# Expert rows of a routed layer rounded up to 128 instead of 256, two experts to a tile

### What does this kernel compute?

```python
h = tokenizer(x)                          # 16 signals of 4000 samples -> 16 x 250 tokens of 256
h = h + attention(layernorm(h))
x = layernorm(h)
probs = softmax(x @ router_w + router_b)  # 4000 tokens, E = 8 experts
topv, topi = top_k(probs, 2)
gates = sum(one_hot(topi, E) * topv[..., None], axis=-2)
out = zeros_like(x)
for e in range(E):                        # w1[e]: 256 x 1024, w2[e]: 1024 x 256
    a = gelu(x @ w1[e] + b1[e])
    out = out + gates[..., e:e + 1] * (a @ w2[e] + b2[e])
h = h + out
```

### Which lines change?

A block of rows of one expert is now 128 rows, and regions are padded to 128. 70 such halves are enough, and 35 tiles of two halves each are run; each half has its own entry in the table, and its own expert for w1, b1, gate, b2 and w2. In `up` the weights of a half are loaded and multiplied with its 128 rows, so a tile has 96 matmuls in place of 48; `down` had its two halves of 128 rows apart already. ScalarE applies gelu to 128 columns at a time. GpSimd keeps two targets, and waits for each earlier addition ahead of the next. Some buffers of the attention stage now share memory, because the table is longer.

```diff
-ROWS = 256
-RP = ROWS // 128
+ROWS = 128
+RP = 2
+WIDE = RP * ROWS
 REGION = 4256
 NTILE = (NTOK * TOPK + E * (ROWS - 1)) // ROWS
 PW = 272
-NTAB = NTILE + 2
+NPAIR = (NTILE + 1) // 2
+NTAB = RP * NPAIR
...
-                queue.dma_start(rows[bass.ds(at, ROWS), :].rearrange("(t p) w -> p t w", p=128),
-                                padding).then_inc(padded, 16)
+                queue.dma_start(rows[bass.ds(at, ROWS), :], padding).then_inc(padded, 16)
...
-        LOOPED = (NTILE - 2) // 2
-
-        def hidden(j, n=1):
-
-            if n == 1:
-                return ps[:, BH + j // JB, (j % JB) * ROWS:(j % JB + 1) * ROWS]
-            return ps[:, BH + j // JB:BH + (j + n) // JB, 0:JB * ROWS]
+        LOOPED = (NPAIR - 2) // 2
+
+        def hidden(j, t):
+
+            return ps[:, BH + j // 2, (j % 2) * WIDE + t * ROWS:(j % 2) * WIDE + (t + 1) * ROWS]
+
+        def experts_of(queue, i):
+            return [queue.value_load(table[0:1, 1, bass.ds(RP * i + t, 1)], min_val=0, max_val=E - 1)
+                    for t in range(RP)]
...
-                    r = sp.value_load(table[0:1, 0, bass.ds(i, 1)], min_val=0, max_val=SPARE)
-                    sp.dma_start(pay[u][:, :, :], rows[bass.ds(r, ROWS), :].rearrange("(t p) w -> p t w", p=128)
-                                 ).then_inc(rows_in[u], 16)
+                    for t in range(RP):
+                        r = sp.value_load(table[0:1, 0, bass.ds(RP * i + t, 1)], min_val=0, max_val=SPARE)
+                        sp.dma_start(pay[u][:, t, :], rows[bass.ds(r, ROWS), :]).then_inc(rows_in[u], 16)
...
-                    e = act.value_load(table[0:1, 1, bass.ds(i, 1)], min_val=0, max_val=E - 1)
+                    e = experts_of(act, i)
                     for j in range(FC):
                         if j % HC == 0:
                             act.wait_ge(h_ps, 2 * i + j // HC + 1)
-                        ins = act.activation(hg[u][:, j, :], hidden(j), ACT.Gelu, bias=b1s[:, bass.ds(e, 1), j])
+                        for t in range(RP):
+                            ins = act.activation(hg[u][:, j, t * ROWS:(t + 1) * ROWS], hidden(j, t), ACT.Gelu,
+                                                 bias=b1s[:, bass.ds(e[t], 1), j])
...
-                    dve.tensor_copy(gate[u][:, :], pay[u][:, :, bass.ds(e + D, 1)].rearrange("p t o -> p (t o)"))
+                    e = experts_of(dve, i)
+                    dve.wait_ge(rows_in[u], 16 * i + 32 - 16 * u)
+                    for t in range(RP):
+                        dve.tensor_copy(gate[u][:, t:t + 1], pay[u][:, t, bass.ds(e[t] + D, 1)])
...
-                    dve.tensor_tensor(yt[u][:, :, :], ps[:, BY + u, :].rearrange("p (t d) -> p t d", d=D),
-                                      b2_all[:, bass.ds(e, 1), :].broadcast_to([128, RP, D]), ALU.add)
+                    for t in range(RP):
+                        dve.tensor_tensor(yt[u][:, t:t + 1, :], ps[:, BY + u, t * D:(t + 1) * D].unsqueeze(1),
+                                          b2_all[:, bass.ds(e[t], 1), :], ALU.add)
...
                 def add(i, u, first):
+
                     if not first:
-
-                        pool.wait_ge(y_added, 16 * RP * i)
+                        pool.wait_ge(ticks, RP * i)
                     pool.wait_ge(y_ready, i + 1)
-
-                    pool.tensor_tensor(target[:, :], toki[u][:, :], zero[:, :], ALU.add)
-                    pool.drain()
-
+                    pool.tensor_tensor(target[:, u, :], toki[u][:, :], zero[:, :], ALU.add).then_inc(targets, 1)
+                    pool.wait_ge(targets, i + 1)
                     for t in range(RP):
+                        if not (first and t == 0):
+
+                            pool.wait_ge(y_added, 16 * (RP * i + t))
+                        pool.tensor_tensor(tick[:, t:t + 1], zero[0:1, t:t + 1], zero[0:1, t:t + 1],
+                                           ALU.add).then_inc(ticks, 1)
                         pool.indirect_dma_start(
-                            out=acc[:, :], out_offset=bass.IndirectOffsetOnAxis(ap=target[:, t:t + 1], axis=0),
+                            out=acc[:, :], out_offset=bass.IndirectOffsetOnAxis(ap=target[:, u, t:t + 1], axis=0),
                             in_=yt[u][:, t, :], in_offset=None, compute_op=ALU.add).then_inc(y_added, 16)
...
-                    return pe.value_load(table[0:1, 1, bass.ds(i, 1)], min_val=0, max_val=E - 1)
+                    return experts_of(pe, i)
...
-                        n = 0
-                        for c in range(DC):
-                            for wp, xp in ((0, 0), (0, 1), (1, 0)):
-                                w = ws[:, bass.ds(e, 1), c, 0, j // 2, wp, j % 2 * 128:(j % 2 + 1) * 128].rearrange(
-                                    "p o f -> p (o f)")
-                                mm = pe.matmul(hidden(j), w, xs[u][:, c, xp, :], start=n == 0, stop=n == 3 * DC - 1)
-                                n += 1
+                        for t in range(RP):
+                            n = 0
+                            for c in range(DC):
+                                for wp, xp in ((0, 0), (0, 1), (1, 0)):
+                                    w = ws[:, bass.ds(e[t], 1), c, 0, j // 2, wp,
+                                           j % 2 * 128:(j % 2 + 1) * 128].rearrange("p o f -> p (o f)")
+                                    mm = pe.matmul(hidden(j, t), w, xs[u][:, c, xp, t * ROWS:(t + 1) * ROWS],
+                                                   start=n == 0, stop=n == 3 * DC - 1)
+                                    n += 1
...
-                                w = ws[:, bass.ds(e, 1), j // 4, 1, j % 4, wp, :].rearrange("p o d -> p (o d)")
+                                w = ws[:, bass.ds(e[t], 1), j // 4, 1, j % 4, wp, :].rearrange("p o d -> p (o d)")
```

More of the change, by code:

```diff
@@ L69, in sb @@
             return c.enter_context(nc.sbuf_tensor(name, shape, dt))
-        acc = nc.dram_tensor("acc", (NTOK + ROWS, D), F32, kind="Internal").ap()
-        rows = nc.dram_tensor("rows", (E * REGION + ROWS, PW), F32, kind="Internal").ap()
+        acc = nc.dram_tensor("acc", (NTOK + WIDE, D), F32, kind="Internal").ap()
+        rows = nc.dram_tensor("rows", (E * REGION + WIDE, PW), F32, kind="Internal").ap()
         ps = ctx.enter_context(nc.psum_tensor("ps", [128, 8, 512], F32))
@@ L150, in _ @@
                 sp.wait_ge(consts, 1)
-                sp.dma_start(acc[NTOK:NTOK + ROWS, :].rearrange("(t p) d -> p t d", p=128),
+                sp.dma_start(acc[NTOK:NTOK + WIDE, :].rearrange("(t p) d -> p t d", p=128),
                              zrow[:, :, :]).then_inc(zero_out, 16)
@@ L343, in attention @@
         ones = sb("ones", [TT, 128], BF16)
-        iota_i = sb("iota_i", [TT, E], I32)
         iota_e = sb("iota_e", [TT, 1, E], F32)
-        tok_i = sb("tok_i", [TT, 2], I32)
         token = sb("token", [TT, 2], F32)
-        reg_i = sb("reg_i", [128, E], I32)
         minus_half = sb("minus_half", [TT, 2], F32)
@@ L374, in attention @@
         crow = setup_part[0:1, 3 * D:3 * D + 512].rearrange("p (k n) -> p k n", n=128)
+        free = 3 * D + 512
+        iota_i = setup_part[0:TT, free:free + E].bitcast(I32)
+        reg_i = setup_part[:, free + E:free + 2 * E].bitcast(I32)
+        tok_i = setup_part[0:TT, free + 2 * E:free + 2 * E + 2].bitcast(I32)
         taken = [0]
@@ L394, in attention @@
         row_f, any_f, exp_f = (carve(1, [NTAB]) for _ in range(3))
-        part_i, part = carve(128, [RP], I32), carve(128, [RP])
-        padding = carve(128, [RP, PW])
+        part_i, part = carve(128, [1], I32), carve(128, [1])
+        padding = carve(128, [PW])
         os_ = sb("os", [128, NG, S], F32)
@@ L403, in attention @@
         lg = sb("lg", [TT, 2, E], F32)
-        lgx = sb("lgx", [TT, 2, E], F32)
         ex = sb("ex", [TT, 2, E], F32)
@@ L609, in _ @@
                 sp.wait_ge(pads_ready, 1)
-                sp.dma_start(rows[SPARE:SPARE + ROWS, :].rearrange("(t p) w -> p t w", p=128),
-                             padding).then_inc(padded, 16)
+                sp.dma_start(rows[SPARE:SPARE + ROWS, :], padding).then_inc(padded, 16)
                 pad(sp, range(0, E, 2))
@@ L667, in exp_logits @@
                     act.wait_ge(lg_ready, b + 1)
-                    act.activation(ex[:, :, :], lgx[:, :, :], ACT.Exp).then_inc(lg_exp, 1)
+                    act.activation(ex[:, :, :], ex[:, :, :], ACT.Exp).then_inc(lg_exp, 1)
                 def normalise(h, k, dst, done):
@@ L797, in _ @@
                 pool.iota(exp_i, pattern=[[1, E]], base=0, channel_multiplier=0)
-                pool.iota(part_i, pattern=[[128, RP]], base=0, channel_multiplier=1)
+                pool.iota(part_i, pattern=[[128, 1]], base=0, channel_multiplier=1)
                 pool.memset(padding, 0.0)
@@ L894, in logits @@
                     dve.drain()
-                    dve.tensor_tensor(lgx[:, :, :], lg[:, :, :], top[:, :, 0:1].broadcast_to([TT, 2, E]),
```

(59 more changed lines are left out.)

### What did one profiled run look like?

The page is one execution under the profiler, slowest core; times in us unless marked ns, Lnnn a source line. Parts: engine busy times, 40 slices in busy tenths (PEclk is TensorE's granted clock), DMA queues, the critical chain, the costliest instruction groups (busy, mean ns, idle before and its releaser), DMA issues. The chain is left out here.

```text
span 1203.1 us, 27257 instructions
## 1 busy us (share of the span) xinstructions
PE 1016.8 (85%) x8478; PEld 824.2 (69%) x8479; DVE 677.6 (56%) x1802; ACT 539.5 (45%) x1056; POOL 250.6 (21%) x285
## 2 busy tenths in 40 slices
PE   3991899999899999998898417999999999999991
PEld 3881666676666666766665216888888888888881
DVE  3112567867777677876774333555555555555550
ACT  2221467666776667776675102323323233233230
POOL 0002000201222212220122310322323323233232
PEclk9996689978999899998998657999999999999996
DMA  3222011212222222221222241323223233233225
GB/s 39 64 64 70 22 38 57 77 49 64 68 79 79 70 73 76 70 74 54 70 75 60 71 113 62 56 36 54 49 41 54 38 52 54 36 54 51 39 37 154
DMA packets 85302, 73.48 MB, mean 61 GB/s; under 512 B 26780, under 2 KB 82902, under 8 KB 85078
## 3 DMA queue, kind: packets, MB, share of 16 engines
q1 hardware_dynamic: 56438, 52.91, 15.7%
q0 software_dynamic: 19424, 19.01, 9.2%
q10 hardware_dynamic: 9408, 1.15, 0.7%
HBM read 43.08 MB, written 33.98 MB: 64 GB/s over the span
## 5 line engine op out<-in xcount | busy, mean ns | idle before, releaser
L1422 ACT ACTIVATE hg<-ps,b1s 128x256 f32<-128x256 f32 x312 | 122.3, 475 | 298.3 <-PE ps L1563 298.3
L1563 PE MATMUL ps<-xs,ws 128*128 128x256 bf16 x1872 | 216.3, 277 | 21.5 <-issue 15.4
L1563 PEld LDWEIGHTS ps<-xs,ws 128*128 x1872 | 183.7, 99 | 51.0 <-issue 27.3
L1578 PE MATMUL ps<-ws,hs 128*128 x1872 | 210.6, 273 | 0.0
L1578 PEld LDWEIGHTS ps<-ws,hs 128*128 128x128 bf16 x1872 | 183.0, 98 | 20.9
L1524 POOL DMA_INDIRECT acc<-yt,target x78 | 126.1, 1617 | 48.6 <-issue 48.6
L779 POOL DMA_INDIRECT rows<-pay,slot x64 | 77.9, 1218 | 255.3 <-DVE slot L944 226.3
L1465 DVE CAST hs<-hg 128x1024 bf16<-128x1024 f32 x78 | 56.2, 720 | 112.1 <-ACT hg L1422 112.1
L625 ACT ACTIVATE p<-ps 125x752 f32<-125x752 f32 x128 | 101.9, 796 | 36.6 <-PE ps L1107 35.3
L641 ACT ACTIVATE qs<-ps 2x500 fp32r<-2x500 f32 x128 | 74.2, 580 | 52.7 <-PE ps L1139 51.3
L1467 DVE TENSOR_TENSOR hs<-hg,hs 128x1024 bf16<-128x1024 f32 x78 | 95.6, 1225 | 2.7
(11 more groups left out here) (200 smaller groups left out, 1612.2 us busy)
## 6 DMA issues: line engine op xcount, KB each, us to landing
wraw<-in_L_ffn_w SPq DMA_DIRECT2D x128, 128.0 KB
tile_in<-rows SPq DMA_DIRECT2D x39, 272.0 KB, 3.0
h_ln<-acc SPq DMA_DIRECT2D x17, 250.0 KB
acc<-hout SPq DMA_DIRECT2D x16, 250.0 KB
h_new<-acc SPq DMA_DIRECT2D x16, 250.0 KB
acc<-h_new SPq DMA_DIRECT2D x16, 250.0 KB
out<-acc SPq DMA_DIRECT2D x1, 4000.0 KB, 14.3
rows<-p SPq DMA_DIRECT2D x5, 272.0 KB, 5.9
```

What stands on the lines that cost most here:

```text
L1422: ins = act.activation(hg[u][:, j, :], hidden(j), ACT.Gelu, bias=b1s[:, bass.ds(e, 1), j])
L1563: mm = pe.matmul(hidden(j), w, xs[u][:, c, xp, :], start=n == 0, stop=n == 3 * DC - 1)
L1578: mm = pe.matmul(ps[:, BY + u, t * D:(t + 1) * D], hs[u][:, j, hp, t * 128:(t + 1) * 128], w, start=j == 0 and hp == 0 and wp == 0, stop=j ...
```

### How fast was the old version?

| | |
|---|---|
| time, median of 3 runs | 1217.65 us (1206.76 to 1224.64) |
| time of the profiled execution | 1204.98 us |
| its span in the profile | 1203.1 us |
| TensorE busy, matmuls | 1016.8 us, 85% |
| TensorE weight loads | 824.2 us, 69% |
| VectorE, ScalarE, GpSimd busy | 677.6, 539.5, 250.6 us |
| first turn of the expert stage starts | at 721.73 us |
| last matmul of the expert stage ends | at about 1178.5 us |
| TensorE busy from 790 to 840 us | 48.12 of 50 us, granted clock 1.00 |

### What was expected?

TensorE was taken to set the expert stage's pace: two tiles become 24.1 us, 17.5 such pairs 422 us against 19.5 x 22.87 = 446 us, 24 us less, so 1194 us, range 1172 to 1260.

### Did it help?

The edit cost 6.8% of the run time.

| | before | after |
|---|---|---|
| median of 10 runs, us | 1217.53 (1206.76 to 1224.64) | 1304.38 (1290.69 to 1314.34) |
| ratio, 95% interval | 1 | 1.0677 [1.0625, 1.073] |
| span of the profiled execution, us | 1203.1 | 1296.1 |
| first turn of the expert stage starts at, us | 721.73 | 719.37 |
| from there to the end, us | 481.4 | 576.7 |

The loss lies behind the first turn of the expert stage, where the changed kernel takes 95.3 us more.

What follows compares the result with a forecast made beforehand.

Steps and rivals of the forecast that it cites:

- Four tiles fewer are worth 46 us: Expert stage, paced by TensorE: four fewer tiles save 4 x 11.4 = 46 us, all on the path to the end.
- 96 short matmuls take 5.8 us instead of 5.4: Up projection: 96 matmuls of 128 columns with loads, 60 ns each allowed, 5.8 us against 5.41, 0.4 us more per tile.
- The gap at the loop turn grows by 0.45 us: TensorE's issue gap, 0.87 us per two tiles, grows by perhaps 0.45 us as six experts are read instead of three.
- The rival, in which loads don't hide and cost 99 ns each (1315 us): Up projection takes 9.5 us, a tile 4.1 us more, kernel about 1315 us; some such loss one chance in four.
- GpSimd's additions off the path: GpSimd's additions, now one at a time, were left off the path, with no time counted for them.
- Longer table and shorter padding stores cancel: The longer table's cost and the shorter padding stores' gain were let cancel, with no net time counted.
- about 81 ns between pairs of load and matmul of 128 columns: Skill page's pace for the up projection: 7.8 us, kernel about 1260 us; the tokenizer's short group did not agree.

### Why was the prediction wrong?

The prediction was 1194 us, 2% faster; measured were 1304 us, 6.8% slower. The main cause is that two experts per tile double the work of TensorE's instruction queue: 64 address steps per up projection instead of 32, and six reads of the table at each loop turn instead of three. With both put back to the old numbers, by giving both halves of a tile the first half's expert on TensorE, and the rest of the change kept, the kernel took 1178.9 us, 2.9% less than before.

- **Four tiles fewer are worth 46 us: right.** The stage was bound by TensorE, and with one expert per tile on TensorE, 35 tiles took 34.8 us less than 39 from the first turn to the end. The rest of the 46 us went mainly into slightly longer up projections, 5.36 and 5.49 us instead of 5.24, and a longer end, 29.4 us instead of 24.6 behind the last matmul.
- **96 short matmuls take 5.8 us instead of 5.4: the step that failed.** The pace was taken from six matmuls of the tokenizer whose addresses are fixed. Load and matmul do overlap, and 56 to 57 ns was the right figure for the array: the split put alone into the old kernel ran at 56 ns and cost nothing measurable in the median (1217.83 us beside 1217.26). What was left out is that each half has addresses of its own. A step and the next one start 124 ns apart in the queue, two are needed for three matmuls, and so the up projection took 7.71 us, and 8.18 us behind the loop turn. Against 5.24 us that is 5.41 us in two tiles, by estimate 17.5 x 5.41 = 95 us. With fixed addresses and the same loads it took 5.36 us and the kernel 1231.3 us; with all steps and three reads it took 7.80 us at a granted clock of 1.00, so the clock isn't the cause. A smaller slip is in the 5.4 us, which run to the last result: from start to start it was 5.24 us, so the prediction's own 5.8 us were nearly 0.6 us more per tile and not 0.4.
- **The gap at the loop turn grows by 0.45 us: mis-sized, measured 2.71 us.** No row stood behind the 0.45 us, though in the trace of the kernel before the three reads start 0.75 us apart. In the changed kernel a read costs the queue about 0.77 us, and with three more the way from the branch at the loop's end to the next up projection grew by 2.24 us, from 2.88 to 5.12 us; three reads already left 0.87 us of idle time before, and so nothing was left to hide further ones. The other 0.47 us come from the address steps: with 64 in each up projection TensorE's queue comes to the loop's end 1.54 us ahead of the last matmul's end and not 2.01 us. Over 16 loop turns this is 43 us. With three reads and all address steps the gap fell to 1.32 us; with six reads and fixed addresses in the up projection it was 3.09 us.
- **The rival, in which loads don't hide and cost 99 ns each (1315 us): near in time, wrong in mechanism.** The loads hide at 56 ns apart.
- **GpSimd's additions off the path: right but for the end.** In the steady stage TensorE was idle at the loop turns alone, and those gaps are its own queue's. Behind the last tile the wait between the two additions shows: the second starts 4.15 us after the first, where it was 1.85 us before, and the first 6.26 us after VectorE's first operation on that tile's result instead of 4.28 us. From that operation to the end of the span it was 1203.1 - 1178.50 = 24.6 us before and 1296.1 - 1267.18 = 28.9 us after, 4.3 us more.
- **Longer table and shorter padding stores cancel: near enough.** The wait of the expert stage's first turn for its rows went from 21.19 to 18.68 us; the two parts were not measured apart.

The sum with the measured terms: 95 + 43 + 4 - 46 = 96 us, beside 95.3 us from the first turn to the end in the two profiles. It is that close partly by chance: the 95 us take every tile as one of the steady stage, and with the first tiles as they ran, which were slow before the change too (the first up projection took 7.70 us there and 8.35 us after), the up projections account for about 92 us.

The Trainium skill's page "TensorE: Matmul & The Clock Gate" (section "Back-to-back issue gap") states about 81 ns between pairs of load and matmul of 128 columns. The changed kernel ran near that figure, at 80 ns, but because of its address steps: where these didn't press, the same pairs ran 56 ns apart for 96 in a row, and the measurement decides.

### What carries over to other kernels?

When matmuls get shorter, count what the instruction queue has to do for each: how many different addresses known only at run time, and what that costs against the array's time. Here two steps of 124 ns stood against three matmuls, hidden at 109 ns each and exposed at 56. A pace should be read from matmuls with the same kind of address, and a gain in rows is only kept if what selects the weights does not double with it.

### What did the runs show of the hardware?

- The address step itself lasts 46 ns, but a queue that has to follow each with a load gets on by 124 ns per step; the page of the profile and its busy shares show nothing of it, TensorE counts as 82% busy.
- A table read into a register holds TensorE's queue for 0.77 us; its load alone lasts 0.30 us.
- Address steps also cost the queue its lead over the array. At the loop's end it was 2.01 us ahead of the last matmul's end in the kernel before, with fixed addresses, with one expert per tile and with the split alone; with 64 steps in each up projection it was 1.54 us ahead.
- A gap can cost more than its length, but gaps of one length need not cost the same. With fixed addresses, after 3.09 us without a matmul the granted clock was 0.64 in a stretch of 3 us, and the up projection there took 7.00 us instead of 5.36. This length came behind 12 of the 15 gaps of about 3 us; behind the other three, no shorter, it took 5.37 us. The first of these two lines is one of the three (5.53 us to its last result), the second one of the 12:

```profile
828.50 5.53 PE L1574 MATMUL ps<-xs,ws 128*128 128x128 bf16 x96 [3.08 <-issue]
853.83 7.16 PE L1574 MATMUL ps<-xs,ws 128*128 128x128 bf16 x96 [3.08 <-issue]
```

With gaps of 0.9 us (one expert per tile) the up projection behind the gap took 5.49 us. In the changed kernel the clock fell in the same way:

```profile
920.00:923.00 3.00, 0.85 (x8) 1.00 0.00 0
923.00:926.00 3.00, 1.57 (x18) 0.91 0.11 5
926.00:929.00 3.00, 3.00 (x32) 0.53 0.61 131
929.00:932.00 3.00, 3.00 (x47) 1.00 0.38 44
```

Its up projection there was only 0.47 us longer than the next one. At the lower clock about 30 matmuls ran 107 ns apart, but some 20 behind them ran 56 ns apart, because address steps had meanwhile run ahead. With three reads (1.32 us of gap) the up projection behind the gap was 0.51 us longer too, 8.31 us beside 7.80, at a granted clock of 1.00. So this 0.5 us can't be put down to the clock. What differs is the start: in the changed kernel an up projection without a gap ahead of it begins with 17 intervals of 56 ns, for steps that ran ahead during `down`, and behind the gap the steps hold up the loads from the first ones on. By estimate 17 x (83 - 56) ns = 0.46 us.
